# Seven half products for a pair of row tiles instead of eight, in a split-float32 matmul with per-sequence adapters

## The edit

Two row tiles now form a group of 256 rows, and W is cut in two halves along each side. The eight half products of a group (two tiles, two halves of the inner dimension, two halves of the outputs) are replaced by seven in the Winograd form of Strassen's method. Seven operands of W (B11, B21, T2, T1, T4, T3, B22) are made and split once at the start, by VectorE, ScalarE and, for two of them, GpSimd; seven operands of x (A11, A12 and the sums S2, S1, S3, S4 beside A22) are made for every group, the four sums by GpSimd, and each is split as before. A product is 4 slices of the inner dimension in 3 passes; for six of the seven these are two matmuls of 256 or 272 columns (16 columns of A stand beside each half), for S4 it is one of 512. Three products are chained in one pair of PSUM banks, acc_u, and its intermediate states are copied to SBUF by ScalarE and added by VectorE to the other products. The bias is no longer added by VectorE but is two more rows of the adapter's matmul. B is loaded and turned for four tiles at once on 128 partitions, and its rows are stacked for each tile by DMA. Core of the diff (lines removed are shown for TensorE's step only; what else is dropped stands in the listing above):

```diff
+A11, A12, S2, S1, A22, S3, S4 = range(7)
+PRODUCTS = 7
+B11, B21, T2, T1, T4, T3, B22 = range(7)
+WITH_A = (B11, B21, T1, T4)
...
+        x_src = {A22: x_turned[:, 1, KH:KT], S1: s_sum[:, 0], S2: s_sum[:, 1],
+                 S3: x_turned[:, 1, 0:KH], S4: x_turned[:, 0, KH:KT]}
+        def cols(h):
+            return slice(QUART * h, QUART * h + QUART)
+        def w_src(i, h):
+            b11, b21 = w_turned[0][:, 0:KH, cols(h)], w_turned[0][:, KH:KT, cols(h)]
+            b12, b22 = w_turned[1][:, 0:KH, cols(h)], w_turned[1][:, KH:KT, cols(h)]
+            return {B11: b11, B21: b21, T1: b11, T2: t2_sum[:, :, cols(h)], T3: b12, T4: b21, B22: b22}[i]
+        def w_part(i, part, h):
+            return w_op[i][:, part, :, h, 0:QUART]
...
+            def stack_b(g, t, odd, pair):
+                j = 2 * odd + t
+                if j == 1:
+                    sp.wait_ge(b_ready, sp.snap(pair + 1))
+                if since(1, g):
+                    for n in range(2):
+                        sp.wait_ge(lora_done[t][n], sp.snap(g))
+                for k, part in enumerate((b_high, b_high, b_low)):
+                    sp.dma_start(b_moving[t][Q * k:Q * k + Q, :].bitcast(F32),
+                                 part[Q * j:Q * j + Q, :].bitcast(F32)).then_inc(b_stacked[t], 16)
...
+            def sums(g):
+                pool.wait_ge(x_is_turned[1], g + 1)
+                if since(1, g):
+                    pool.wait_ge(x_ready[S1], g)
+                nc.gpsimd.tensor_tensor(s_sum[:, 0], x_turned[:, 1, 0:KH], x_turned[:, 1, KH:KT],
+                                        ALU.add).then_inc(s_ready[S1], 1)
+                pool.wait_ge(x_is_turned[0], g + 1)
+                pool.wait_ge(s_ready[S1], g + 1)
+                if since(1, g):
+                    pool.wait_ge(x_ready[S2], g)
+                nc.gpsimd.tensor_tensor(s_sum[:, 1], s_sum[:, 0], x_turned[:, 0, 0:KH],
+                                        ALU.subtract).then_inc(s_ready[S2], 1)
+                nc.gpsimd.tensor_tensor(x_turned[:, 1, 0:KH], x_turned[:, 0, 0:KH], x_turned[:, 1, 0:KH],
+                                        ALU.subtract).then_inc(s_ready[S3], 1)
+                pool.wait_ge(x_ready[A12], g + 1)
+                pool.wait_ge(s_ready[S2], g + 1)
+                nc.gpsimd.tensor_tensor(x_turned[:, 0, KH:KT], x_turned[:, 0, KH:KT], s_sum[:, 1],
+                                        ALU.subtract).then_inc(s_ready[S4], 1)
+            def differ(g):
+                pool.wait_ge(a_is_turned[1], g + 1)
+                nc.gpsimd.tensor_tensor(a_turned[:, 1, 1], a_turned[:, 1, 1], a_turned[:, 1, 0],
+                                        ALU.subtract).then_inc(a_differs, 1)
...
+            for h in range(2):
+                pool.wait_ge(t_ready[T2], h + 1)
+                pool.wait_ge(w_ready[B21], h + 1)
+                nc.gpsimd.tensor_tensor(w_src(T4, h), w_src(B21, h), w_src(T2, h), ALU.subtract).then_inc(t_ready[T4], 1)
+            for h in range(2):
+                b12 = w_src(T3, h)
+                nc.gpsimd.tensor_tensor(b12, w_src(B22, h), b12, ALU.subtract).then_inc(t_ready[T3], 1)
+            def window(g, odd, pair):
+                sums(g + 1)
+                differ(g + 1)
...
+            def copy_u1(g):
+                act.wait_ge(made[A11], g + 1)
+                if since(1, g):
+                    act.wait_ge(result_ready[0][0], g)
+                nc.scalar.copy(u1[:, :, :], acc_u[:, :, 0:WIDE]).then_inc(u1_ready, 1)
+            def copy_u2(g):
+                act.wait_ge(made[S2], g + 1)
+                if since(1, g):
+                    act.wait_ge(result_ready[1][0], g)
+                    act.wait_ge(result_ready[1][1], g)
+                nc.scalar.copy(u23[:, :, :], acc_u[:, :, 0:QUART]).then_inc(u2_ready, 1)
+            def copy_u3(g):
+                act.wait_ge(made[S3], g + 1)
+                act.wait_ge(u4_ready, g + 1)
+                nc.scalar.copy(u23[:, :, :], acc_u[:, :, 0:QUART]).then_inc(u3_ready, 1)
...
+            def window(g, odd, pair):
+                if isinstance(g, int) and g == 0:
+                    return
+                copy_u1(g)
+                high_x01(g + 1)
+                copy_h(g, 0)
+                high_a(g + 1, 0)
+                copy_u2(g)
+                high_x(g + 1, S2)
+                high_x(g + 1, S1)
+                if odd:
+                    high_b(pair + 1)
+                high_x(g + 1, A22)
+                high_a(g + 1, 1)
+                copy_h(g, 1)
+                copy_u3(g)
+                high_x(g + 1, S3)
+                high_x(g + 1, S4)
...
-            def step(t, b, pair, two_more):
-                pe.wait_ge(x_ready, t + 1)
-                pe.wait_ge(a_ready, t + 1)
-                pe.wait_ge(result_ready, t - 1)
-                for k in range(KT):
-                    for part, w in PASSES:
-                        for n, (col, width, _, _) in enumerate(PIECES[b]):
-                            mm = nc.tensor.matmul(acc[b][n][:, 0:width], x_split[:, b, part, k, :],
-                                                  w[:, k, col:col + width],
-                                                  start=(k == 0 and part == 0 and w is w_high),
-                                                  stop=False, skip_group_check=True)
-                    if k == KT - 1:
-                        mm.then_inc(base_done, 1)
-                    if k == 2:
-                        turn_h(t - 1)
-                    if k == 4:
-                        lora(t - 1, 1 - b)
...
+            PASSES = ((0, 0), (0, 1), (1, 0))
+            def product(i, g, acc, first, after=None):
+                pe.wait_ge(x_ready[A12 if i == A11 else i], g + 1)
+                if isinstance(g, int) and g == 0:
+                    pe.wait_ge(w_ready[i], 2)
+                width = WIDE if i in WITH_A else QUART
+                for k in range(KH):
+                    for part, w_part_n in PASSES:
+                        still = x_op[:, part, i, P * k:P * k + P]
+                        start = first and k == 0 and part == 0 and w_part_n == 0
+                        if acc is acc_f:
+                            mm = nc.tensor.matmul(acc_f[:, :], still,
+                                                  w_op[i][:, w_part_n, k].rearrange("p h c -> p (h c)"),
+                                                  start=start, stop=False, skip_group_check=True)
+                        else:
+                            for h in range(2):
+                                mm = nc.tensor.matmul(acc[:, h, 0:width], still, w_op[i][:, w_part_n, k, h, :],
+                                                      start=start, stop=False, skip_group_check=True)
+                    if k == KH - 1:
+                        mm.then_inc(made[i], 1)
+                    if after is not None:
+                        after(k)
...
+            def group(g):
+                def turn_first(k):
+                    if k == 2:
+                        turn_h(g, 0)
+                def add_first(k):
+                    if k == 0:
+                        lora(g, 0, 0, acc_x)
+                def turn_second(k):
+                    if k == 2:
+                        turn_h(g, 1)
+                def add_second(k):
+                    if k == 0:
+                        lora(g, 1, 0, acc_x)
+                        pe.wait_ge(u4_ready, g + 1)
+                        lora(g, 1, 1, acc_y)
+                pe.wait_ge(a_ready[0], g + 1)
+                if since(1, g):
+                    pe.wait_ge(u3_ready, g)
+                product(A11, g, acc_u, True)
+                if since(1, g):
+                    pe.wait_ge(result_ready[1][0], g)
+                product(A12, g, acc_x, True)
+                pe.wait_ge(u1_ready, g + 1)
+                product(S2, g, acc_u, False, turn_first)
+                pe.wait_ge(a_ready[1], g + 1)
+                if since(1, g):
+                    pe.wait_ge(result_ready[1][1], g)
+                product(S1, g, acc_y, True, add_first)
+                pe.wait_ge(result_ready[0][0], g + 1)
+                product(A22, g, acc_x, True)
+                pe.wait_ge(u2_ready, g + 1)
+                product(S3, g, acc_u, False, turn_second)
+                if since(1, g):
+                    pe.wait_ge(result_ready[0][1], g)
+                product(S4, g, acc_f, True, add_second)
+                lora(g, 0, 1, acc_f)
...
+            def split_h(g, t):
+                if t == 0:
+                    dve.wait_ge(made[A12], g + 1)
+                    dve.wait_ge(u1_ready, g + 1)
+                    part = u1[:, :, QUART:WIDE]
+                else:
+                    dve.wait_ge(made[A22], g + 1)
+                    dve.wait_ge(y_h_ready, g + 1)
+                    part = y_h[:, :, :]
+                if since(1, g):
+                    dve.wait_ge(h_is_turned[t], g)
+                for s in range(SPT):
```

(270 more changed lines are left out.)

594 lines of the change are left out of this document (226 added, 368 removed).

## The program it belongs to

```python
# x: (128, 64, 1024) float32, ids: (128,) int32, W: (1024, 1024), bias: (1024,)
# lora_A: (32, 16, 1024), lora_B: (32, 1024, 16)
result = jnp.einsum('bsd,od->bso', x, base_weight) + base_bias
A = lora_A_w[adapter_ids]
Bw = lora_B_w[adapter_ids]
h = jnp.einsum('bsd,brd->bsr', x, A)
lora_out = jnp.einsum('bsr,bor->bso', h, Bw)
return x + result + lora_out
```

## Where the time went without the edit

| | us |
|---|---|
| median of 3 runs | 808.71 |
| lowest, highest | 808.53, 808.90 |
| span of the profiled execution | 806.6 |
| TensorE busy | 781.5 (97%) |
| TensorE weight loads busy | 713.3 (88%) |
| VectorE busy | 567.7 (70%) |
| ScalarE busy | 241.5 (30%) |
| GpSimd busy | 20.0 (2%) |

### Its profile

One profiled execution on the slowest core, in us unless ns is written; L12 is line 12 of the kernel. 1 busy time (PEld: TensorE's weight loads), 2 busy tenths in 40 slices (PEclk: granted clock), 3 DMA queues, 4 the chain that ended last, 5 costly groups with the idle time before them and its releaser, 6 DMA issues.

```text
span 806.6 us, 15257 instructions
## 1 busy us (share of the span) xinstructions
PE 781.5 (97%) x4912; PEld 713.3 (88%) x4912; DVE 567.7 (70%) x1038; ACT 241.5 (30%) x330; POOL 20.0 (2%) x51
## 2 busy tenths in 40 slices
PE   1799999999999999999999999999999999999998
PEld 1789999999999999999999999999999999999997
DVE  4876676676676676676676677677677677677775
ACT  2333223223223323323323323322322322322322
POOL 5400000000000000000000000000000000000000
PEclk9999999999999999999999999999999999999999
DMA  9733324324424323323323323324334334334312
GB/s 201 172 90 117 122 80 124 120 78 124 123 79 125 121 80 124 119 83 124 119 83 124 116 86 124 114 87 124 110 92 124 107 94 123 105 96 124 106 63 79
DMA packets 74493, 88.77 MB, mean 110 GB/s; under 512 B 8561, under 2 KB 62066, under 8 KB 74482
## 3 DMA queue, kind: packets, MB, share of 16 engines
q1 hardware_dynamic: 73906, 88.11, 36.5%
q10 hardware_dynamic: 576, 0.52, 0.3%
HBM read 55.05 MB, written 33.55 MB: 110 GB/s over the span
## 4 chain that ended last, share of the span: by engine, by line
PE 93%; issue 2%; DVE 2%; DMA 1%; POOL 1%; SPq 1%; ACT 1%; ACTq 0%; POOLq 0%; DVEq 0%
PE acc L463 87%; PE acc L408 4%; DMA w_raw<-in_L_cond_base_weight 1%; PE acc L484 1%; PE h_turned L402 1%; DVE b_turned L561 1%; POOL w_raw L295 1%; SPq L215 0%; DVE result L574 0%; SPq L198 0%; ACT b_moving L356 0%; ACT b_moving L355 0%; POOL ids_f L324 0%; POOL ids_ok L326 0%; SPq L183 0%
## 5 line engine op out<-in xcount | busy, mean ns | idle before, releaser
L463 PE MATMUL acc<-w_high,x_split 128*128 128x512 f32 (+2 forms) x2928 | 565.7, 324 | 1.3 <-DVE w_low L531 1.3
L463 PEld LDWEIGHTS acc<-w_high,x_split 128*128 128x128 f32 x2928 | 468.9, 188 | 43.2 <-DVE x_split L515 1.5
L463 PE MATMUL acc<-w_low,x_split 128*128 128x512 f32 (+2 forms) x1464 | 314.5, 323 | 0.0
L463 PEld LDWEIGHTS acc<-w_low,x_split 128*128 128x128 f32 x1464 | 248.3, 188 | 21.4
L568 DVE TENSOR_TENSOR b_moving<-b_turned,b_moving 32x1024 fp32r<-32x1024 f32 x64 | 77.9, 1218 | 137.0 <-ACT b_moving L356 137.0
L355 ACT CAST b_moving<-b_turned 32x1024 fp32r<-32x1024 f32 x64 | 67.1, 1048 | 312.6 <-DVE b_turned L561 312.6
L343 ACT CAST x_split<-x_turned 128x1024 fp32r<-128x1024 f32 x64 | 67.1, 1049 | 226.3 <-DVE x_turned L508 223.6
L561 DVE STREAM_TRANSPOSE b_turned<-b_raw 32x1024 f32<-32x1024 f32 x64 | 131.7, 2057 | 0.1
L515 DVE TENSOR_TENSOR x_split<-x_turned,x_split 128x1024 fp32r<-128x1024 f32 x64 | 78.4, 1224 | 44.5 <-ACT x_split L343 44.5
L574 DVE TENSOR_TENSOR result<-acc,bias_all 128x256 f32<-128x256 f32 (+1 forms) x192 | 86.7, 507 | 32.4 <-PE acc L408 32.4
L508 DVE STREAM_TRANSPOSE x_turned<-x_raw 128x1024 f32<-128x1024 f32 x64 | 79.7, 1246 | 9.6 <-DMA x_raw<-in_x 7.7
(11 more groups left out here) (28 smaller groups left out, 135.5 us busy)
## 6 DMA issues: line engine op xcount, KB each, us to landing
x_raw<-in_x SPq DMA_DIRECT2D x256, 128.0 KB, 3.2
out<-result SPq DMA_DIRECT2D x63, 512.0 KB, 2.9
a_raw<-in_L_cond_lora_A_w SPq DMA_DIRECT2D x128, 64.0 KB
b_raw<-in_L_cond_lora_B_w SPq DMA_DIRECT2D x128, 64.0 KB, 1.8
w_raw<-in_L_cond_base_weight SPq DMA_DIRECT2D x12, 256.0 KB, 8.4
w_raw<-in_L_cond_base_weight ACTq DMA_DIRECT2D x4, 128.0 KB, 5.0
w_raw<-in_L_cond_base_weight SPq DMA_DIRECT2D x4, 128.0 KB, 6.1
bias_all<-in_L_cond_base_bias SPq DMA_DIRECT2D x1, 512.0 KB, 4.4
```

The lines of the kernel that those rows point to most:

```text
L463: mm = nc.tensor.matmul(acc[b][n][:, 0:width], x_split[:, b, part, k, :], w[:, k, col:col + width], start=(k == 0 and part == 0 and w is w ...
```

## Expected

The prediction took TensorE to bound the steady part. From 808.7 us it subtracted 77 for TensorE's saving and added 19 for the longer start and 6 for late hand-overs: 757 us, range 743 to 784.

## On the chip

Change in run time: +19.4%.

The changed kernel took 965.83 us (median of 4 runs, 965.36 to 966.56) against 808.72 us before; the ratio is 1.194, with a 95% interval of 1.193 to 1.196. Page of the kernel after: busy times, slices of the span and the chain that ended last.

A forecast was written before the change was run, and what follows sets the result against it.

The forecast's parts named there:

- The other engines must keep up: Steady loop, per pair of tiles: VectorE about 16.5 us and GpSimd 5.5 us, within TensorE's 21.8 us; 0.2 us lost.
- TensorE's gain: Steady loop: fewer matmul columns, about 12 ns over per matmul; a pair takes 21.8 us instead of 24.2, 2.4 us less.
- The 77 us: Steady loop: TensorE's saving of 2.4 us per pair of tiles, summed over 32 pairs.
- The start: Before the first pair's last product: more low parts, sums and panels of W; end near 68 us, 19 us lost.
- the 6 us allowed for late hand-overs: Whole loop: waits between engines at hand-overs, allowed at 0.2 us per pair, 6 us in the sum.
- The rival in the forecast: Loop: VectorE, slowed by GpSimd sharing memory, makes each pair wait 2 us more, 64 us in all, near 820 us; slower 0.04.

## Looking back

### Why the prediction was wrong

The forecast was 757 us, 6% faster; measured were 965.83 us, 19% slower. The time lies far outside the range of 743 to 784, and the sign is wrong.

**The main cause is SyncE's issue queue, which the prediction did not price at all.** SyncE issues all the DMAs of the loop. The new loop has 52 of them per two groups of 256 rows: 12 for the stacking of B's rows, which did not exist before, 8 stores in place of 4, and the same 16 for x, 8 for A and 8 for B. An issue takes 0.4 to 0.7 us of the queue, and each of 16 reads of adapter numbers takes about 0.7 us besides. With what lies between them that is 45.0 us, measured where the queue ran without a pause, against 43.5 us of TensorE's work. Worse is the order. B is loaded for four tiles at once, in every second group, here called odd, and its eight loads stood behind two stackings, three stores, eight x loads and four A loads. They were out 24.3 us after the group's start; VectorE, whose order has B's transposition before the split of h, waited 11.9 us for them in each of 15 odd groups, and TensorE stopped for h. The odd group took 34.1 us beside 21.75 us for the even one. With only the place of these loads in the queue changed, the kernel took 792.74 us, 173 us less. With B's reads and loads made a single load besides, which leaves out the choice of B's adapters and takes the queue off the limit altogether, it took 770.36 us. What VectorE's order adds was not tried by itself: no run has the split of h in front of B's transposition.

**"The other engines must keep up" is the step that failed.** I summed VectorE's and GpSimd's work and allowed 0.2 us per pair of tiles for late hand-overs. Those sums were right: 16.5 us for VectorE and 5.5 for GpSimd were forecast, and 16.8 and 5.8 us a group were measured with the queue relieved. But I counted no issue time, and so put the hand-over from SyncE to VectorE at nothing; it cost 11.9 us in every odd group. In the kernel before, SyncE waited 226 us in all for results to store: the queue had room and did not show on the path, and I did not lay that room beside the 52 DMAs of the new loop.

**TensorE's gain was right.** The forecast was 12 ns above the columns for each matmul and 21.8 us for a group; the changed kernel's undisturbed even groups took 21.75 us, and with the queue relieved every group after the second took 21.8 us, 2.4 us less than the pair of tiles before. The 77 us are there, once TensorE is fed.

**The start was under-sized.** I forecast the end of the first group near 68 us; the second group's first product came at 81.8 us. In the first group TensorE waited 17.7 us for the operands of its third product and 7.8 us before the first adapter matmul. VectorE's two low parts of T2 took 3.39 us each beside GpSimd's sums, 1.22 in the run with the sums of x cut short, and the two bias rows took 3.3 us on VectorE. The run with the queue relieved still had this start (81.95 us, 14 us above the forecast), and its second group took 28.3 us in place of 21.8, another 6.5. It ended at 770.36 us, only 13 us above the forecast, because the 6 us allowed for late hand-overs hardly came due.

**The rival in the forecast, VectorE slowed by GpSimd until every pair waits 2 us, named the wrong cause with a nearer sign.** With GpSimd's four sums cut to 16 of 512 elements the changed kernel took 962.84 us, 3 us less; with the queue relieved the same cut gave 6 us, 770.36 to 764.20. The mechanism is there, but small: the split of h comes about 0.1 us late in each group, and the rest of the 6 us is in the first two groups. So this is a cost of under 1%, not of 19%. Putting the issue work elsewhere was no cure either: with B's stacking issued by ScalarE and B's loads first, the kernel took 791.57 us, as ScalarE's copy out of PSUM then stood behind six issues, which were stretched from 4.0 to 6.2 us where SyncE issued at the same time, and TensorE waited 23.9 us for it.

**A stopped TensorE cost a little more than its stop.** After the idle 10 us the granted clock is 0.50, the 1.2 GHz level, for the next 3 us, so that six 256-column matmuls took 1.28 us where they take 0.71. This is 1 to 2 us in each odd group, part of the 12.4 us that an odd group loses.

### What to carry to other kernels

Price the engine that issues the DMAs like any other: count its DMAs, register reads and waits per loop turn, times what the trace has for one, and lay the sum beside the bound engine's turn. Then look at the order in that queue: a load that stands late in the row is ready only when all in front of it have been issued and all their waits are over, and a consumer that runs in order passes the delay on to work that never needed the data. When a rewrite cuts arithmetic by an eighth, the parts that it makes smaller and more numerous are where the gain can go.

### What the runs showed of the hardware that was not expected

- One plain DMA costs about 0.5 us of its issuer's queue: eight x loads take some 3.9 us. A read of an adapter number from SBUF into a register with its checks costs about 0.7 us: eight in 5.8 us. The Trainium skill, in "Perfetto Trace Analysis", section "What "DMA-bound" means", names the issuing engine's sequencer, solid with DMA slices, as one of three limits. The trace with B's loads moved forward is close to that case: the queue holds 69% of the chain, in which the reads of adapter numbers alone are 18% and the DMA issues make up the rest.
- Issues of two queues at the same moments were stretched. With the stacking on ScalarE, six of its issues took 4.0 us where SyncE issued a single store beside them, and 6.2 us where it issued stores and loads of x. Single issues of ScalarE rose from 0.61 us (median) to as much as 1.78 us, and two of SyncE's x loads took 1.14 and 1.28 us, where the median is 0.33.
- Small VectorE operations in SBUF are held up by GpSimd's. The low part of A, 128x128, has a median of 288 ns and a maximum of 1,397 ns, and its mean went from 553 to 288 ns when the sums were cut; the cast of h, 128x32, has a median of 181 ns and a maximum of 1,308 ns. The Trainium skill, in "SBUF — State Buffer", section "SBUF: two separate sides", says that a VectorE operation with two SBUF inputs and a GpSimd operation that reads SBUF exclude each other for the whole instruction, and that the loser blocks. The trace agrees for the small operations: one of 193 ns took 1.17 us, beginning at 528.74 us inside a GpSimd sum (528.53 to 529.85 us) and ending within 0.1 us of it. The 1,024-element low part of x, at 1.21 us in all runs, shows no such stretch; GpSimd's next sum waits for it.
